# A routed feed-forward kernel: how many blocks of tokens fill the tiles that lead the work list

## Chip, cores and metric

The kernel runs on one core of a Trainium2 chip. The metric is device microseconds of one execution. Instruction names are those of the profile: PE is TensorE, DVE VectorE, ACT ScalarE, POOL GpSimd and SP SyncE.

## What is computed

The input is 16 x 512 tokens of 128 values. A layer is applied in three parts, each with a layer norm ahead of it and added to what it was given: half of a mixture-of-experts feed-forward, an attention, and half of the same feed-forward again.

```python
x = x + 0.5 * ffn(layernorm(x))
x = x + attn(layernorm(x))        # 4 key tiles of 128, softmax per tile, sum of weights divides
x = x + 0.5 * ffn(layernorm(x))

def ffn(x):                       # D = 128, F = 256, E = 8 experts, top 2
    scores = x @ router           # gates = sigmoid of the two largest scores, 0 elsewhere
    for e: out += (silu((x*gate_e) @ w_in[e]) * ((x*gate_e) @ w_sw[e])) @ w_out[e]
    return out + (silu(x @ w_in_sh.T) * (x @ w_sw_sh.T)) @ w_out_sh.T
```

## The kernel before

The 8192 tokens are 16 blocks (NB) of 512 tokens. Each feed-forward has two parts.

In the first part every block is normalised, scored and ranked. POOL then writes each token's row twice into a DRAM tensor, `pairs`, once for each of its two experts, by an indirect DMA for every 128 rows: 8 of these a block, 128 in all (line 463 in the first feed-forward, line 1222 in the second, where this work runs beside the attention). Every expert has a region of `pairs`, and rows stand in it in the order of the tokens. SP writes padding behind the last row of each region (line 360).

In the second part (`experts`) the rows are worked off in tiles of 256 rows of one expert. There are NT = 71 tiles. A tile's row in `pairs` and its expert come from a list that DVE works out on the chip (`dve_table_ends`, `dve_table_starts`, `dve_table_rows`). First stand the tiles that are sure to be full once the first HELD + 1 blocks are ranked, in the order in which the blocks fill them; then the other tiles that those blocks began; then, block by block, the tiles that later blocks begin. At least READY of the first kind exist whatever the routing is.

For every tile SP loads 256 rows from `pairs` (tile XS, in the first feed-forward a part of XTR; line 1012); ACT multiplies by the gate (line 1032), PE turns the tile (line 1104), ACT and DVE split it into a high and a low part (lines 1045 and 940), DVE copies the expert's weights (`weights`, a cast of 128 x 1024, line 928), PE does the up projections (lines 1095 to 1097), ACT and DVE the gated product (lines 1060 and 934), PE the down projection (line 1119), ACT takes the result out of PSUM (`send`, line 1052), and POOL scatters it to the DRAM tensor `results` with two indirect DMAs (line 989). XS has XB = 10 buffers: the load of tile i waits in SP's queue until the result rows of tile i - 10 have landed (`y_sent`). ACT works in program order: the gate of tile i + 3 stands ahead of the result of tile i - 1.

SP's queue holds one more wait, ahead of the load of tile READY:

```python
HELD = 2
READY = PER * (HELD + 1) - (E - 1)        # PER = 4 tiles a block: 5
...
if i == READY:
    for n, s in enumerate(sent):
        sp.wait_ge(s, SENT * len(range(n, NB, len(sent))))   # every scatter into pairs has landed
```

The loads ahead of it wait for the scatters of the first HELD + 1 blocks alone.

The two result rows of every token are summed block by block while the tiles go on. `quarter_place(u)` says after which tile a quarter of a block is complete, and `sum_place(b)` at which tile DVE sums block b; SP loads the quarters (lines 1144 and 1688) behind the load of tile quarter_place + 10, DVE sums at tile sum_place (lines 1149 and 1701) and adds to X one tile later (lines 1154 and 1708). In the second feed-forward the finished blocks are stored at `store_place(b)`, 16 halves of shared-expert tiles are woven in among the 71 tiles, and five blocks of the shared expert follow at the end.

```python
def quarter_place(u):
    return max(u + FIRST - 1, PER * HELD + FIRST - 1 + (3 * u + 3) // 4)   # FIRST = 11
def sum_place(b):
    return quarter_place(4 * b + 3) + 4
```

Of the kernel before, what the change touches and what calls it, by code (L numbers as in the profile page):

```python
# [40 lines left out]
def macaron(nc, batch, wq, bq, wk, bk, wv, bv, wo, bo, router, w_in_sh, w_out_sh, w_sw_sh,  # L41
# [16 lines left out]
    DUMMY = 8  # L58
    FIRST = E - 1 + TOPK * W // (2 * P)
    PER = TOPK * W // (2 * P)  # L60
    HELD = 2
    READY = PER * (HELD + 1) - (E - 1)
    NG = NB + 1
    assert NTAB <= P
# [22 lines left out]
    with ExitStack() as ctx:  # L87
        def sb(name, shape, dt=F32, mem=ctx):
            return mem.enter_context(nc.sbuf_tensor(name, shape, dt))
# [44 lines left out]
        tin = sb("tin", [P, 2, NG, E], I32)  # L134
        begun = sb("begun", [P, HELD + 2, E])
        opened = sb("opened", [P, NG + 1, E])
# [134 lines left out]
        def dve_table_ends(dve, st, ffn):  # L271
# [5 lines left out]
            st.settle()  # L277
            st.did(dve.tensor_scalar(tin[:, 0, 0, :], tfl[:, HELD, :], 0.0, None, ALU.add))
            st.did(dve.tensor_scalar(tin[:, 0, 1:NG, :], tfl[:, 0:NB, :], float(2 * P - 1), None, ALU.add))
            st.settle()  # L280
            st.did(dve.tensor_scalar(tin[:, 1, :, :], tin[:, 0, :, :], 8, None, ALU.arith_shift_right))
            st.settle()
            st.did(dve.tensor_copy(begun[:, :, :], tin[:, 1, 0:HELD + 2, :]))
            st.did(dve.tensor_copy(opened[:, HELD + 2:NG + 1, :], tin[:, 1, HELD + 1:NG, :]))
            st.settle()
            st.did(dve.tensor_tensor(opened[:, 1:HELD + 2, :], begun[:, 1:HELD + 2, :],
                                     begun[:, 0, :].unsqueeze(1).to_broadcast([P, HELD + 1, E]), ALU.min))
# [1477 lines left out]
```

## Time and profile before

| | us |
|---|---|
| median of 3 runs | 915.17 (913.69 to 920.29) |
| the profiled execution | 916.05 |
| its span, first to last instruction | 914.3 |
| mean granted TensorE clock of it | 0.95 |

The first `experts` stage lies from about 186 to 398 us of the span, the second from about 662 to 892 us. Times in rows count from the start of the span. In a row of the timeline the first two numbers are start and duration in us, and the bracket at the end is the idle time of the engine ahead of it and what ended it.

### The profile page before, as it was taken

The numbers are of one execution on the slowest core, as the hardware profiler recorded it, in microseconds if no ns is written. First come the engines' busy times: TensorE is split into PE (matmuls) and PEld (weight loads), VectorE is DVE, ScalarE is ACT, GpSimd is POOL, SyncE is SP. The second block draws the span as 40 slices with busy tenths as digits, with TensorE's granted clock in tenths as the row PEclk, the third lists the DMA queues.
The fourth block names the chain that finished last, engine by engine and source line by source line (L and its number), as shares of the span: only waits on it lengthen the run. The fifth ranks groups of instructions, "written<-read, shape, count | busy, mean of one in ns | idle before, by whom it ended". The sixth has DMA issues, their size and how long they took to land.

```text
span 914.3 us, 19543 instructions
## 1 busy us (share of the span) xinstructions
PE 817.6 (89%) x5765; PEld 721.4 (79%) x5765; DVE 674.9 (74%) x2191; ACT 573.6 (63%) x1670; POOL 607.7 (66%) x689
## 2 busy tenths in 40 slices
PE   3696877679998999979999999998799999999998
PEld 3475666579998899945777777777599999999997
DVE  6787865746667888836888899897766667777765
ACT  3422432137776677679989899873267667766662
POOL 3888888877777777730466767667656667666670
PEclk9787978889999999989999999998899999999999
DMA  9711111434355555420011111111443345555433
GB/s 243 207 48 49 46 46 49 91 92 111 100 154 149 157 148 142 124 70 1 24 36 37 40 39 42 36 40 45 88 109 91 83 135 164 166 165 144 141 96 101
DMA packets 114091, 88.02 MB, mean 96 GB/s; under 512 B 14595, under 2 KB 103302, under 8 KB 113990
## 3 DMA queue, kind: packets, MB, share of 16 engines
q1 hardware_dynamic: 95840, 51.09, 22.1%
q0 software_dynamic: 17280, 35.69, 12.0%
q8 instruction: 50, 0.82, 0.4%
q14 instruction: 51, 0.42, 0.2%
q10 hardware_dynamic: 870, 0.01, 0.1%
HBM read 43.68 MB, written 43.04 MB: 95 GB/s over the span
## 4 chain that ended last, share of the span: by engine, by line
PE 50%; POOL 30%; issue 9%; DMA 5%; DVE 3%; ACT 2%; SPq 0%; DVEq 0%; POOLq 0%; ACTq 0%
POOL pairs L463 14%; POOL results L989 10%; PE bank L1119 9%; PE bank L1567 5%; PE bank L1591 5%; PE bank L1095 5%; PE bank L1096 5%; PE bank L1097 5%; POOL pairs L1222 3%; PE bank L1577 3%; POOL PAY L454 3%; PE bank L1104 2%; PE bank L1556 2%; PE bank L1544 2%; DMA Y<-results 1%
## 5 line engine op out<-in xcount | busy, mean ns | idle before, releaser
L989 POOL DMA_INDIRECT results<-YO,XS x142 | 149.9, 1056 | 77.7 <-ACT YO L1052 39.9
L1222 POOL DMA_INDIRECT pairs<-PAY,POS x128 | 137.0, 1071 | 75.8 <-DVE POS L259 37.9
L1095 PE MATMUL bank<-round_b,round_a 128*128 128x256 f32 x568 | 172.6, 304 | 11.7 <-DVE round_a L928 10.6
L989 POOL DMA_INDIRECT results<-XTR x142 | 147.1, 1036 | 49.3 <-issue 40.2
L934 DVE TENSOR_TENSOR big<-bank,big 128x512 f32<-128x512 f32 x158 | 109.1, 690 | 87.8 <-PE bank L1097 85.4
L1097 PE MATMUL bank<-round_b,round_a 128*128 128x256 f32 x568 | 161.0, 283 | 0.0
L1096 PE MATMUL bank<-round_b,round_a 128*128 128x256 f32 x568 | 160.9, 283 | 0.0
L463 POOL DMA_INDIRECT pairs<-PAY,POS x128 | 128.3, 1003 | 40.5 <-issue 19.7
L1119 PE MATMUL bank<-WOE,big 128*128 x1136 | 151.2, 276 | 0.1
L1060 ACT ACTIVATE big<-bank 128x512 f32<-128x512 f32 x158 | 94.7, 599 | 75.1 <-PE bank L1097 75.0
L1119 PEld LDWEIGHTS bank<-WOE,big 128*128 128x128 f32 x1136 | 139.1, 193 | 0.6 <-issue 0.5
L1095 PEld LDWEIGHTS bank<-round_b,round_a 128*128 128x128 f32 x568 | 108.8, 192 | 13.7 <-DVE round_b L940 10.6
L1096 PEld LDWEIGHTS bank<-round_b,round_a 128*128 128x128 f32 x568 | 109.0, 192 | 0.0
L1097 PEld LDWEIGHTS bank<-round_b,round_a 128*128 128x128 f32 x568 | 108.7, 191 | 0.0
L928 DVE CAST round_a<-WE 128x1024 fp32r x142 | 99.3, 699 | 0.3 <-issue 0.3
L513 ACT ACTIVATE big<-bank 128x512 f32<-128x512 f32 x32 | 19.1, 596 | 115.4 <-PE bank L698 115.4
L1439 ACT ACTIVATE big<-bank,NM 128x128 f32<-128x128 f32 x256 | 90.9, 382 | 0.9 <-DVE NM L1246 0.9
L1591 PEld LDWEIGHTS bank<-V,PT 128*128 128x128 f32 x512 | 64.2, 198 | 6.7 <-issue 6.7
L1591 PE MATMUL bank<-V,PT 128*128 128x128 f32 x512 | 68.3, 283 | 0.0
L1567 PE MATMUL bank<-KT,QT 128*128 128x512 f32 x128 | 65.9, 598 | 2.3 <-ACT big L1439 2.1
L1045 ACT ACTIVATE round_b<-bank 128x256 fp32r<-128x256 f32 x142 | 54.6, 384 | 14.5 <-PE bank L1104 8.9
L940 DVE TENSOR_TENSOR round_b<-bank,round_b 128x256 fp32r<-128x256 f32 x142 | 59.2, 417 | 5.6 <-ACT round_b L1045 5.0
(240 smaller groups left out, 1814.9 us busy)
## 6 DMA issues: line engine op xcount, KB each, us to landing
XTR<-pairs SPq DMA_DIRECT2D x71, 130.0 KB
XS<-pairs SPq DMA_DIRECT2D x71, 130.0 KB
Y<-results SPq DMA_DIRECT2D x64, 128.0 KB
YF<-results SPq DMA_DIRECT2D x64, 128.0 KB
pairs<-PAY,POS POOLq DMA_INDIRECT x256, 2.4
out<-X SPq DMA_DIRECT2D x16, 256.0 KB, 3.0
results<-XTR POOLq DMA_INDIRECT x142, 2.6
results<-YO,XS POOLq DMA_INDIRECT x142, 2.4
```

Of the source, the lines that this page charges most:

```text
L463: pool.indirect_dma_start(pairs, bass.IndirectOffsetOnAxis(ap=POS[:, b % RB, j, c:c + 1], axis=0), PAY[:, b % RB, c, j, :], None).then_inc ...
L928: dve.tensor_copy(WX[:, n % 2, :, :].rearrange("p h f -> p (h f)"), WE[:, ds(e * 4 * F, 4 * F)]).then_inc(k["e_weights"], 1)
L934: dve.tensor_tensor(HT[:, n % 2, :], bank[4 + n % 2][:, :], SG[:, n % 2, :], ALU.mult)\
L989: pool.indirect_dma_start(results, bass.IndirectOffsetOnAxis(ap=XS[:, u, j, AT_DEST:AT_DEST + 1].bitcast(U32), axis=0), YO[:, u, j, :], No ...
L1060: act.activation(SG[:, i % 2, :], bank[2 + i % 2][:, :], ACT.Silu).then_inc(k["e_silu"], 1)
L1095: pe.matmul(ps, wl[:, w], hi, start=True, stop=False)
L1096: pe.matmul(ps, wh[:, w], lo, start=False, stop=False)
L1097: mm = pe.matmul(ps, wh[:, w], hi, start=False, stop=True)
L1119: mm = pe.matmul(chunk(bank[6 + n % 2], j), HT[:, n % 2, (2 * c + j) * P:(2 * c + j + 1) * P], w, start=(c == 0), stop=(c == FC - 1))
L1222: pool.indirect_dma_start(pairs, bass.IndirectOffsetOnAxis(ap=POS[:, b % AB, j, c:c + 1], axis=0), PAY[:, b % AB, c, j, :], None).then_inc ...
L1567: pe.matmul(bank[4 + a % 2][:, :], QT[:, b % 2, a * P:(a + 1) * P], KT[:, b % 2, :], start=True, stop=True).then_inc(s_made[a], 1)
L1591: mm = pe.matmul(chunk(bank[2], a), PT[:, a % 2, g * P:(g + 1) * P], V[:, b % 2, g, :], start=False, stop=(a == BT - 1 and g == G - 1))
```

## The change

One constant changes. HELD is 3 in place of 2, and with it READY = 4 x 4 - 7 = 9 in place of 5. Four blocks in place of three fill the leading tiles of each list. The sums of the result rows follow: `PER * HELD + FIRST - 1` is 22 in place of 18, so `sum_place(b)` goes from max(4b + 17, 3b + 25) to max(4b + 17, 3b + 29). Blocks 0 to 8 are summed 4 tiles later, blocks 9, 10 and 11 3, 2 and 1 tiles later, and blocks 12 to 15 where they were. Blocks 0 to 12 then stand 3 tiles apart; before, this held for blocks 0 to 8, and from there they stood 4 apart. `store_place` moves with the sums. Some small tiles of the list's arithmetic (`begun`, `opened`) change their number of columns by 8.

```diff
     DUMMY = 8
     FIRST = E - 1 + TOPK * W // (2 * P)
     PER = TOPK * W // (2 * P)
-    HELD = 2
+    HELD = 3
     READY = PER * (HELD + 1) - (E - 1)
     NG = NB + 1
     assert NTAB <= P
```

## Rows read from the trace of the kernel before

**Rows 1.** The page: busy time of each engine, and the chain that ended last.
```profile
PE 817.6 (89%) x5765; PEld 721.4 (79%) x5765; DVE 674.9 (74%) x2191; ACT 573.6 (63%) x1670; POOL 607.7 (66%) x689
...
PE 50%; POOL 30%; issue 9%; DMA 5%; DVE 3%; ACT 2%; SPq 0%; DVEq 0%; POOLq 0%; ACTq 0%
```

**Rows 2.** POOL's result scatters, 186 to 398 us: busy, mean ns | idle before.
```profile
L989 POOL DMA_INDIRECT results<-XTR x142 | 147.1, 1036 | 49.3 <-issue 40.2 <-ACT XTR L1052 9.0
```

**Rows 3.** Timeline of ACT, 180 to 225 us.
```profile
199.25 0.39 ACT L1052 ACTIVATE XTR<-bank 128x256 f32<-128x256 f32 x1 [0.22 <-PE bank L1119]
199.97 0.60 ACT L1060 ACTIVATE big<-bank 128x512 f32<-128x512 f32 x1 [0.33 <-PE bank L1097]
205.03 0.40 ACT L1032 ACTIVATE XTR<-XTR 128x128 f32<-128x128 f32 x1 [4.47 <-DMA XTR<-pairs]
...
207.54 0.39 ACT L1052 ACTIVATE XTR<-bank 128x256 f32<-128x256 f32 x1
...
210.08 0.39 ACT L1052 ACTIVATE XTR<-bank 128x256 f32<-128x256 f32 x1 [0.22 <-PE bank L1119]
```

**Rows 4.** Timeline of POOL, 201 to 300 us.
```profile
200.25 0.97 POOL L463 DMA_INDIRECT pairs<-PAY,POS  x1 [0.30 <-issue]
201.53 0.97 POOL L989 DMA_INDIRECT results<-XTR  x1 [0.30 <-issue]
...
206.54 1.06 POOL L989 DMA_INDIRECT results<-XTR  x1 [2.77 <-ACT XTR L1052]
207.91 1.34 POOL L989 DMA_INDIRECT results<-XTR  x1 [0.30 <-issue]
209.56 1.23 POOL L989 DMA_INDIRECT results<-XTR  x1 [0.30 <-issue]
...
212.37 0.97 POOL L989 DMA_INDIRECT results<-XTR  x1 [0.31 <-issue]
...
265.84 0.96 POOL L989 DMA_INDIRECT results<-XTR  x1 [0.30 <-issue]
```

**Rows 5.** The chain of work that ended last, 186 to 300 us: start, us, what.
```profile
200.25 2.28 DMA pairs<-PAY,POS
...
202.80 2.21 DMA XTR<-pairs
```

**Rows 6.** SP's queue: waits of 185 to 206 us (total, times, longest); timeline of 183 to 190 us.
```profile
SPq L1009 <- DMA pairs<-PAY,POS: 13.4, 2, 11.0
SPq L993 <- DMA pairs<-pad_rows: 5.8, 1, 5.8
...
186.30 2.70 SPq L1012 DMA_DIRECT2D XTR<-pairs  x5
```

**Rows 7.** Timeline of DVE: sums of blocks 0, 2, 8 and 12.
```profile
265.90 0.69 DVE L1149 TENSOR_TENSOR Y<-Y 128x512 f32<-128x512 f32 x1 [2.82 <-DMA Y<-results]
...
283.09 0.69 DVE L1149 TENSOR_TENSOR Y<-Y 128x512 f32<-128x512 f32 x1 [2.78 <-DMA Y<-results]
...
334.41 0.68 DVE L1149 TENSOR_TENSOR Y<-Y 128x512 f32<-128x512 f32 x1
...
378.79 0.69 DVE L1149 TENSOR_TENSOR Y<-Y 128x512 f32<-128x512 f32 x1 [1.51 <-DMA Y<-results]
```

**Rows 8.** Timeline of DVE: three of the weight casts.
```profile
199.15 0.68 DVE L928 CAST round_a<-WE 128x1024 fp32r x1
...
207.73 0.69 DVE L928 CAST round_a<-WE 128x1024 fp32r x1
...
212.53 0.68 DVE L928 CAST round_a<-WE 128x1024 fp32r x1
```

**Rows 9.** The second feed-forward: timelines of POOL and ACT; engines' busy time, 800 to 865 us.
```profile
663.32 0.96 POOL L1222 DMA_INDIRECT pairs<-PAY,POS  x1 [0.31 <-issue]
...
675.61 0.39 ACT L1032 ACTIVATE XG<-XS 128x128 f32<-128x128 f32 x1
...
800.00:865.00 65.00, 65.00 (x565) 65.00 (x564) 48.77 (x91) 45.48 (x117) 45.26 (x43) 1.00 0.55 152
```

## Prediction

> **What bounds the kernel now.** I read the page first. Its busy shares name PE, and its chain gives PE half of the span and POOL 30% [rows 1]; but shares mix stages, and the change touches two only: the two expert stages, where a list of 71 tiles is worked off. So the second view is POOL's groups within the first of them. 142 result scatters take 147.1 us there, and of 49.3 us idle ahead of them 40.2 is the 0.3 us of issue that stands before every one; only 9.0 us is waiting for ACT, issue included [rows 2]. POOL is all but full: two scatters and two issues are a tile's price. From 212.37 to 265.84 us 42 scatters follow each other, so one costs 53.47 / 42 = 1.273 us and a tile 2.546 us [rows 4]. ACT hands over results 2.54 us apart (207.54 to 210.08) [rows 3]. POOL and the path through PE have the same pace, POOL a tile's beginning later.
>
> The third view is the timeline about the start of that stage, where the wait that the change moves is. ACT finishes the gate product of tile 2 at 200.57 and then stands 4.47 us until 205.03, for rows of `pairs` [rows 3]. Tile 5 is what it waits for: two gate scalings a tile stand ahead, and SP had issued five loads by 189.0 [rows 6]. SP itself stood 13.4 us at the wait ahead of tile READY [rows 6]. The chain says what ended it: the last of the scatters into `pairs`, issued at 200.25, landed 2.28 us later, the load went off at 202.80 and landed after 2.21 us, at 205.01 [rows 5]. Because ACT runs in order, the result of tile 1, which stands behind that scaling, came late too, and POOL, done with tile 0, stood 2.77 us until 206.54 [rows 4].
>
> **The change, part by part.** *The wait moves from tile 5 to tile 9 (first feed-forward).* Tiles 5 to 8 load straight behind tile 4. Five loads took 2.70 us, 0.54 each [rows 6], so the ninth is issued by about 191.2. None meets a buffer still in use, since nine is under the ten buffers. Tile 9 still waits for the last scatter and lands at 205.0. ACT asks for tile 5 at 200.57, so for tile 9 at 200.57 + 4 x 2.54 = 210.7: it comes 5.7 us early, and nothing behind it on SP is late.
>
> What is it worth? What is late next is POOL. It ends the scatters into `pairs` at 201.22 and begins results at 201.53 whatever the list says [rows 4]. Without the stall it goes on at 2.546 us a tile, and reaches tile 3 at 201.53 + 6 x 1.273 = 209.17, where before it was there at 212.37 [rows 4]: 3.20 us. Of these 2.47 are the idle time less the usual issue, and 0.09 + 0.37 + 0.26 that three scatters took 1.06, 1.34 and 1.23 in place of 0.97. PE's side agrees: tile 0's result was ready at 199.64 [rows 3]; three tiles on that is 207.26, against 210.47 before, 3.21 us. Results are ready 1.9 us ahead of POOL at tile 3 in both. The low bound of the gain is the idle time alone, 2.5 us, if the three scatters are as slow again.
>
> The three long scatters have a cause that shows in the rows. The one at 207.91 (1.34) met a weight cast of DVE that began at 207.73 and ran to 208.42; the one at 212.37 (0.97) met one that began 0.16 us after it, and lost nothing [rows 4, 8]. So what counts is where in the scatter the cast falls. After the change the next cast after 199.15 comes at 199.15 + 2.54 = 201.69 [rows 8], again 0.16 us behind POOL's start at 201.53. I therefore take the short durations, and 3.2 us.
>
> The Trainium skill has a rule here (SBUF — State Buffer, "Who interferes with whom"): a VectorE copy or cast in a two-port mode takes a port pair that GpSimd needs to write descriptors, and whoever comes second is blocked until the first has ended. The row at 207.91 agrees with that; the one at 212.37 shows that an overlap can be free. It speaks against the change where it removes an accidental good position, and that is a rival below.
>
> *Four more tiles ahead of the first sum.* Sums now start at tile 29 and stand 3 tiles apart up to tile 65. What does a sum cost? From block 0 to block 8 there were 8 intervals of 3 tiles in 334.41 - 265.90 = 68.51 us, 8.56 each, 0.93 over 3 x 2.546. From block 8 to 12 there were 4 intervals of 4 tiles in 44.38 us, 11.10 each, 0.91 over 4 x 2.546 [rows 7]. A sum costs the same at either spacing; DVE waits for the rows to come back, the loop through PE, ACT and POOL is late with it, and it is paid per sum. Between tiles 25 and 65 there were 12 intervals and there are 12 after, in other places: 40 x 2.546 + 12 x 0.92 either way, a change of about zero. The four converted intervals bound it: were each to cost a whole wait like that of 283.09 (2.78 us [rows 7]), it would be 4 x (2.78 - 0.92) = 7.4 us more; were the first two long waits (2.82 and 2.78) to vanish, 5.6 us less. I take zero, because eight dense intervals in a row are in the trace and did not grow.
>
> SP's queue moves with it: the quarter loads of blocks 0 to 11 pass one to four tile loads. They stay behind the load of tile quarter_place + 10 and four tiles ahead of their sum, so the relation that sets DVE's wait is unchanged.
>
> *The list's arithmetic.* Three small DVE steps change by 8 columns. They lie under SP's 5.8 us at the padding [rows 6]; without that cover they would cost hundredths. Zero.
>
> *Attention.* It starts when the first expert stage lets PE and ACT go and keeps its own pace, so it starts and ends 3.2 us earlier.
>
> *Second feed-forward.* The last scatter into `pairs` is issued at 663.32, and the first woven half stands as the sixth item, so ACT asks for tile 5 only at 675.61 and does not wait for it [rows 9]; the wait that moves was hidden. Zero at that place; if the four extra loads delay the first tiles' rows, a few tenths. PE is busy for the whole of 800 to 865 us, DVE 48.77 of 65 [rows 9], so the denser sums have room. Stores move by at most four tiles and stay ahead of the same last blocks.
>
> The sum: -3.2 us, all in the first feed-forward. The profiled execution took 916.05 (span 914.3 and 1.75 around it) and should take 912.85, span 911.1. It stood 0.88 above the median of the runs, so against the median of 915.17 I predict 912.0.
>
> **The rivals.** *The gain does not arrive.* Nine loads in a burst delay the last scatters, or ACT still stalls at another tile, or POOL's stall comes back at the first sum. For it: POOL is full, so any later wait counts. Against it: 5.7 us of margin, and the scatters that ran beside the first five loads lost nothing. Time 915.2, chance 0.10. That the list does not do what it says is part of it.
>
> *Sums packed to tile 65 cost more.* Each of the four converted intervals pays a full wait: +7.4 - 3.2, time 919.4. Against it: eight such intervals at 8.56 us. Chance 0.09.
>
> *The first waits on sums shrink*, because the lag of POOL at tile 29 differs from that at tile 25: up to -5.6 - 3.2, at half of it 909.2. Chance 0.09.
>
> *The casts fall on the scatters (slower).* Place: the 28 tiles between the start and the first sum. If the cast begins before the scatter as at 207.73, each tile pays 0.37 us: 28 x 0.37 = 10.4, less 3.2, time 922.4. It decides once the cast stands a few tenths off the 0.16 us that I worked out. Against it: every lost tenth moves POOL later against the cast, so a bad position should not last. Chance 0.03. By the skill's rule named above alone, every overlap would cost, and this rival would be the forecast; the free overlap at 212.37 is why it is not.
>
> **How the numbers follow.** The forecast, 912.0 within about 1 us, has 0.68; the last hundredth goes to what I have not thought of. 908.5 to 917.5 takes in the forecast, the lost gain, half of the shrunken waits and a part of dearer sums, some 0.83 with the spread of the runs (913.69 to 920.29). A measurement of this kernel tells about 1%, 9 us, from no change: below 906.0 I put 0.03, above 924.3 0.03, between 0.94.
>
> **What would show it.** Right: ACT has no stall near 205 us, POOL's scatters run from 201.5 us without a gap, its tile 3 is at about 209.2, DVE's first sum (tile 29) at about 265.9 - 3.2 + 10.2 = 272.9, and sums 8.5 us apart up to block 12, which ends about 3 us before 378.8. In the second stage nothing moves but the places of the sums. Wrong: casts that stretch scatters ahead of tile 29, waits of DVE on result rows that add up to much more or less than before, or a stall at tile 9.

## The result, and the profile after

The changed kernel took 912.15 us in the median of 16 runs (908.5 to 916.56). The kernel before, run beside it, took 918.05 (16 runs, 912.85 to 920.54). The ratio is 0.9955 with a 95% interval of 0.9938 to 0.9971: 4.1 us less (2.7 to 5.7), where 3.2 were forecast. The medians differ by more, 5.9 us: the runs of the kernel before lie in two groups, 7 from 912.85 to 915.17 and 9 from 917.87 to 920.54, and its median falls in the upper one. By the 1% that the prediction gives a measurement this is no change; the interval alone says that it is a small gain.

The profiled execution of the changed kernel took 912.12 us, with a span of 910.2. The page gives the engines' busy times (answering to [rows 1]) and the chain that ended last; POOL's share of the chain fell from 30% to 27%, and that of DMA from 5% to 3%.

```profile
PE 815.8 (90%) x5765; PEld 720.0 (79%) x5765; DVE 673.3 (74%) x2191; ACT 573.0 (63%) x1670; POOL 606.4 (67%) x689
...
PE 54%; POOL 27%; issue 7%; DVE 5%; DMA 3%; ACT 3%; SPq 0%; DVEq 0%; POOLq 0%; ACTq 0%
```

The result scatters of the first expert stage, as a group, 186 to 398 us (answers to [rows 2]): as long as before, but with 46.1 us of idle time in place of 49.3, 6.2 of it behind ACT in place of 9.0.

```profile
L989 POOL DMA_INDIRECT results<-XTR x142 | 147.3, 1037 | 46.1 <-issue 39.9 <-ACT XTR L1052 6.2
```

POOL's timeline about the start of that stage (answers to [rows 4]): the last scatter into `pairs`, then the result scatters; the one at 208.50 is the first of tile 3.

```profile
199.58 0.97 POOL L463 DMA_INDIRECT pairs<-PAY,POS  x1 [0.30 <-issue]
200.85 0.97 POOL L989 DMA_INDIRECT results<-XTR  x1 [0.30 <-issue]
202.13 0.97 POOL L989 DMA_INDIRECT results<-XTR  x1 [0.30 <-issue]
...
208.50 0.97 POOL L989 DMA_INDIRECT results<-XTR  x1 [0.30 <-issue]
```

ACT's timeline there (answers to [rows 3]): its first gate scaling, and the results of tiles 0 and 1. Of the stall of 4.47 us nothing is left.

```profile
189.61 0.99 ACT L1032 ACTIVATE XTR<-XTR 128x128 f32<-128x128 f32 x3 [3.06 <-DMA XTR<-pairs]
...
197.30 0.39 ACT L1052 ACTIVATE XTR<-bank 128x256 f32<-128x256 f32 x1 [0.22 <-PE bank L1119]
199.85 0.39 ACT L1052 ACTIVATE XTR<-bank 128x256 f32<-128x256 f32 x1 [0.22 <-PE bank L1119]
```

DVE's timeline: a weight cast, and the sums of blocks 0, 8 and 12 (answers to [rows 7, 8]).

```profile
202.29 0.68 DVE L928 CAST round_a<-WE 128x1024 fp32r x1
...
272.11 0.69 DVE L1149 TENSOR_TENSOR Y<-Y 128x512 f32<-128x512 f32 x1 [3.91 <-DMA Y<-results]
...
339.33 0.73 DVE L1149 TENSOR_TENSOR Y<-Y 128x512 f32<-128x512 f32 x1 [0.33 <-DMA Y<-results]
...
374.83 0.69 DVE L1149 TENSOR_TENSOR Y<-Y 128x512 f32<-128x512 f32 x1 [1.76 <-DMA Y<-results]
```

From POOL's first result scatter to that of tile 3 it is 208.50 - 200.85 = 7.65 us; before it was 212.37 - 201.53 = 10.84 [rows 4]. This distance is called d below: it holds the whole price of the early wait, and it doesn't depend on when the stage starts (here 0.68 us earlier, which is none of the change's doing). Attention's first table load on ACT, the mark for the end of the stage, came at 388.95 after 392.24.

### The profile page after: what moved, and what is told of

Same layout as the page of the kernel before. It is cut to its first block, busy times and chain, and to the rows that moved or that the text cites. A ratio compares the mean times of both kernels' runs of the same rounds, so it can differ in the third digit from the quotient of the medians.

```text
span 910.2 us, 19543 instructions
## 1 busy us (share of the span) xinstructions
PE 815.8 (90%) x5765; PEld 720.0 (79%) x5765; DVE 673.3 (74%) x2191; ACT 573.0 (63%) x1670; POOL 606.4 (67%) x689
## 4 chain that ended last, share of the span: by engine, by line
PE 54%; POOL 27%; issue 7%; DVE 5%; DMA 3%; ACT 3%; SPq 0%; DVEq 0%; POOLq 0%; ACTq 0%
POOL pairs L463 14%; POOL results L989 10%; PE bank L1119 10%; PE bank L1591 6%; PE bank L1567 5%; PE bank L1095 5%; PE bank L1096 5%; PE bank L1097 5%; PE bank L1577 3%; POOL PAY L454 3%; PE bank L1104 2%; PE bank L1556 2%; DMA results<-XTR 2%; PE bank L1544 2%; PE bank L1533 1%
## 5 line engine op out<-in xcount | busy, mean ns | idle before, releaser
L989 POOL DMA_INDIRECT results<-XTR x142 | 147.3, 1037 | 46.1 <-issue 39.9
```

What stands on the lines that cost most here:

```text
L989: pool.indirect_dma_start(results, bass.IndirectOffsetOnAxis(ap=XS[:, u, j, AT_DEST:AT_DEST + 1].bitcast(U32), axis=0), YO[:, u, j, :], No ...
```

## The experiments

All kernels are the changed one but for the edit shown, unless the text says that the edit is to the kernel before.

**The wait alone is put back.** With the new list and the new places of the sums, the loads from tile 5 on wait again.

```diff
-    READY = PER * (HELD + 1) - (E - 1)
+    READY = 5
```

> The list of nine leading tiles and the later sums stay; SP waits for all scatters ahead of tile 5 again, in both stages. Theory (the wait's place is the whole change): ACT stalls at tile 5 again, POOL idles 2 to 2.8 us ahead of its third result scatter, and from its first result scatter to that of tile 3 it takes 10 to 11 us in place of 7.65 us; the time is that of the kernel before, ratio 0.998 to 1.002. Rival (the later sums bring the gain): the stall comes back but the ratio stays near 0.9955.

Measured: 917.1 us, ratio 0.9976 (0.9950 to 1.0001). The stall came back, as expected; the ratio fell just below the expected 0.998, and its interval overlaps that of the changed kernel, so the times alone don't show that the wait is the whole change. POOL's timeline, 201 to 214 us of this run:

```profile
201.47 0.97 POOL L989 DMA_INDIRECT results<-XTR  x1 [0.30 <-issue]
...
206.44 1.06 POOL L989 DMA_INDIRECT results<-XTR  x1 [2.73 <-ACT XTR L1052]
...
213.30 0.97 POOL L989 DMA_INDIRECT results<-XTR  x1 [1.61 <-ACT XTR L1052]
```

ACT's results of tiles 2 and 3 in the same run:

```profile
208.38 0.39 ACT L1052 ACTIVATE XTR<-bank 128x256 f32<-128x256 f32 x1 [0.85 <-PE bank L1119]
...
212.64 0.39 ACT L1052 ACTIVATE XTR<-bank 128x256 f32<-128x256 f32 x1 [0.60 <-PE bank L1119]
```

And PE's timeline there:

```profile
205.95 0.69 PE L1104 MATMUL bank<-ident,XTR 128*128 128x128 f32 x2 [4.08 <-ACT XTR L1032]
206.43 1.92 PE L1119 MATMUL bank<-WOE,big 128*128 x8
...
208.57 0.41 PE L1097 MATMUL bank<-round_b,round_a 128*128 128x256 f32 x1
208.78 0.41 PE L1095 MATMUL bank<-round_b,round_a 128*128 128x256 f32 x1
```

The gap of POOL comes back where it was (2.73 us, [rows 4]: 2.77). Behind it stands a second, of 1.61, that the profile of before did not have. PE had stood 4.08 us, and its next matmuls started 0.21 us apart (208.57 to 208.78) and not 0.12 as elsewhere: the lower of the clock's two levels, 1.2 GHz. Results came 212.64 - 208.38 = 4.26 us apart in place of 2.54, and POOL had to wait again at tile 3. Here d is 11.83. The granted clock of 203 to 212 us says the same in one number; the windows view (us, busy time of PE, PEld, DVE, ACT, POOL, granted clock, DMA share, GB/s) of this run:

```profile
203.00:212.00 9.00, 6.05 (x29) 6.05 (x30) 3.55 (x7) 4.50 (x13) 5.05 (x5) 0.62 0.53 134
```

and of the changed kernel, where PE did not stand:

```profile
203.00:212.00 9.00, 9.00 (x80) 9.00 (x79) 5.34 (x10) 7.04 (x19) 6.87 (x8) 1.00 0.41 112
```

**The wait one tile later than it was.** Is all of the distance from 5 to 9 needed?

```diff
-    READY = PER * (HELD + 1) - (E - 1)
+    READY = 6
```

> As the changed kernel, but SP waits ahead of tile 6. Theory (POOL is what is late; it has two tiles of result scatters ahead of it by then): ACT stalls 1 to 3 us at tile 6, POOL's gaps stay at 0.30 us or grow by less than 0.5 us, and the whole gain stays, ratio 0.994 to 0.997. Rival (each tile let through is worth its part): a quarter of the gain, ratio 0.998 to 1.000.

Measured: 914.75 us, ratio 0.9964 (0.9940 to 0.9989). ACT stands at tile 6 for 3.79 us, longer than the 1 to 3 expected, and POOL sees little of it. ACT's row, then POOL's:

```profile
204.47 0.40 ACT L1032 ACTIVATE XTR<-XTR 128x128 f32<-128x128 f32 x1 [3.79 <-DMA XTR<-pairs]
```

```profile
205.98 1.06 POOL L989 DMA_INDIRECT results<-XTR  x1 [0.82 <-ACT XTR L1052]
207.34 1.35 POOL L989 DMA_INDIRECT results<-XTR  x1 [0.30 <-issue]
208.99 1.23 POOL L989 DMA_INDIRECT results<-XTR  x1 [0.31 <-issue]
```

POOL loses 0.82 - 0.30 = 0.52 us to the gap, and the rest up to d = 8.62, 0.97 us above the changed kernel, to the two long scatters at 205.98 and 207.34 (1.06 and 1.35 in place of 0.97). The backlog of results ahead of POOL covers most of an ACT stall of 3.8 us once that stall stands one tile later.

**The sums alone.** The kernel before, with its list and its wait, and only the places of the sums changed:

```diff
-    return max(u + FIRST - 1, PER * HELD + FIRST - 1 + (3 * u + 3) // 4)
+    return max(u + FIRST - 1, PER * (HELD + 1) + FIRST - 1 + (3 * u + 3) // 4)
```

> The list, the wait at tile 5 and all else of the kernel before; only the sums stand where the changed kernel has them. Theory (a sum costs the same at either spacing): ratio 0.998 to 1.002, first result scatters as before, sums of blocks 0 and 12 about 102 to 104 us apart. Rival (dense sums up to tile 65 cost a full wait each): 4 to 8 us slower, ratio 1.004 to 1.009. Rival (the later sums bring the gain): 0.9955.

Measured: 916.13 us, ratio 0.9974 (0.9952 to 0.9995), just below the expected 0.998 again; the rival of dearer sums (1.004 or more) is out. The profiled execution was the longest of its twelve (921.51); POOL has both gaps again, with d at 11.53:

```profile
206.59 1.06 POOL L989 DMA_INDIRECT results<-XTR  x1 [2.92 <-ACT XTR L1052]
...
212.96 0.97 POOL L989 DMA_INDIRECT results<-XTR  x1 [1.11 <-ACT XTR L1052]
```

From the sum of block 0 to that of block 12 it took 107.49 us, which missed the 102 to 104 expected; in the windows view the granted clock among the sums was below 1 in two stretches:

```profile
290.00:320.00 30.00, 25.22 (x192) 24.89 (x191) 22.60 (x58) 16.90 (x44) 20.68 (x19) 0.89 0.54 150
...
350.00:375.00 25.00, 22.37 (x178) 22.05 (x178) 20.78 (x52) 15.53 (x41) 17.20 (x18) 0.93 0.52 144
```

That the clock is what made the sums dearer here is not shown (the profile of before had 0.95 over 260 to 290 us, and 112.89 us in all), and one execution, the longest of twelve, can't price them. Its timed runs and those of the first experiment agree on a ratio near 0.9975, about 2 us, with intervals that reach to zero or almost.

**The second stage as before.** Only there the wait stays at tile 5.

```diff
-    if i == READY:
+    if i == (5 if ffn else READY):
```

> As the changed kernel, but in the second feed-forward SP waits ahead of tile 5 again. Theory (that wait was hidden): no stall of ACT at tile 5 of the second stage, ratio 0.994 to 0.997 as the changed kernel. Rival (part of the gain came from the second stage): ratio 0.997 to 1.000.

Measured: 911.89 us, ratio 0.9944 (0.9917 to 0.9971). ACT asks for tile 5 of that stage without a wait:

```profile
670.63 0.39 ACT L1032 ACTIVATE XG<-XS 128x128 f32<-128x128 f32 x1
```

So no part of the effect is seen to come from the wait in the second stage; the interval of the ratio alone would leave room for some 2 us.

**A sum one tile later.** Rows get one more tile to come back, for blocks 0 to 12.

```diff
-    return quarter_place(4 * b + 3) + 4
+    return quarter_place(4 * b + 3) + (5 if b < 13 else 4)
```

> The changed kernel, with blocks 0 to 12 summed one tile later still, so that the result rows have 2.54 us more to come back. Theory (POOL is all but full, waits of DVE on the rows are mostly taken up by it): those waits fall from 15.7 us to under 5 us, but only POOL's idle time on ACT goes (6.2 us with its issue, some 3 us without), ratio to the kernel before 0.9920 to 0.9955. Rival (the waits themselves are the cost, PE idles 10.8 us in the stretch of sums): 8 to 11 us less than the changed kernel, ratio 0.984 to 0.988.

Measured: 908.84 us, ratio 0.9904 (0.9880 to 0.9928), about 8.8 us below the kernel before and the best of all that compute the whole result. POOL's scatters as a group, and DVE's waits on rows:

```profile
L989 POOL DMA_INDIRECT results<-XTR x142 | 148.1, 1043 | 43.3 <-issue 39.6 <-ACT XTR L1052 3.7
```

```profile
DVE Y L1149 <- DMA Y<-results: 12.0, 7, 2.5
```

The same waits in the changed kernel (total, times, longest):

```profile
DVE Y L1149 <- DMA Y<-results: 15.7, 11, 3.9
```

Block 0 to block 12 took 99.65 us in place of 102.72. It was expected that the waits would fall below 5 us; they didn't, and 7 are left of 11. The ratio lies between the two expected ranges: the gain on the changed kernel, 0.0051 or 4.7 us, is more than the theory gave and less than the rival did. The idle time of POOL's scatters fell by 46.1 - 43.3 = 2.8 us and their busy time rose by 0.8; where the rest of the 4.7 us lies is open.

**Small casts.** In the first stage, from the third tile on, DVE rounds 8 of the 1024 columns of an expert's weights: the experts there compute with weights of others. It takes away the time of the cast, and the matmuls stay.

```diff
-  dve.tensor_copy(WX[...], WE[:, ds(e * 4 * F, 4 * F)])...
+  few = 4 * F if ffn or i < 2 else 8
+  dve.tensor_copy(WX[...][:, 0:few], WE[:, ds(e * 4 * F, few)])...
```

> The changed kernel, but in the first stage DVE copies 8 of 1024 weight columns from the third tile on, so the weights used there are not those of the tile's expert. Theory (the casts stretch the scatters that they overlap): all 142 scatters of the first stage take about 0.97 us, POOL's busy time in it falls from 147.3 to about 138 us, and the time falls by 5 to 9 us. Rival (long scatters have another cause, DVE's sums or DMA traffic): scatters beside sums still take 1.1 to 1.4 us and busy time stays above 143 us.

Measured: 906.6 us, ratio 0.9880 (0.9849 to 0.9911). POOL's group (the code is one line longer) and DVE's waits on rows:

```profile
L990 POOL DMA_INDIRECT results<-XTR x142 | 140.6, 990 | 46.4 <-issue 29.1 <-ACT XTR L1053 17.4
```

```profile
DVE Y L1150 <- DMA Y<-results: 14.5, 11, 3.8
```

The scatters are 147.3 - 140.6 = 6.7 us shorter (about 9 were expected), and the time is some 6.9 us below the changed kernel. DVE waits for rows as before. Block 0 to block 12 took 95.42 us.

**The kernel before with sums one tile later.** It parts the two effects: the list and its wait as before, the sums by the edit above, both shown against the changed kernel:

```diff
-    HELD = 3
+    HELD = 2
...
-    return quarter_place(4 * b + 3) + 4
+    return quarter_place(4 * b + 3) + (5 if b < 13 else 4)
```

> The kernel before (HELD = 2, wait at tile 5) with blocks 0 to 12 summed one tile later, so the stall at tile 5 stays and the rows have more time to come back. Theory (the two are separate costs): the stretch from the first result scatter to that of tile 3 is 10.5 to 12 us, POOL has no gap over 0.5 us among the sums, and the time lies 3 to 5 us above the 908.8 us of the changed kernel with sums one tile later, ratio 0.993 to 0.9965. Rival (slack at the sums takes up the early stall): ratio 0.990 as there.

Measured: 912.56 us, ratio 0.9948 (0.9927 to 0.9969). POOL has the two early gaps, d is 11.53, and behind them no idle time ahead of a scatter that is put down to ACT is over 0.31 us:

```profile
205.12 1.05 POOL L989 DMA_INDIRECT results<-XTR  x1 [2.70 <-ACT XTR L1052]
...
211.71 0.97 POOL L989 DMA_INDIRECT results<-XTR  x1 [1.33 <-ACT XTR L1052]
```

Against 0.9904 with the new list this is 0.0044, 4.0 us: the change is worth the same with either place of the sums, and the difference of d, 11.53 - 7.65 = 3.88 us, is nearly all of it.

**The cast ahead of `low`.** It tests the rival of a bad position: DVE issues the cast of a tile ahead of the step that stood before it.

```diff
-    low(i + 2)
     if i + 2 and not is_half(i + 2):
         weights(i + 2)
+    low(i + 2)
```

> The changed kernel with DVE's weight cast issued ahead of the low-part subtraction in place of behind it, so the cast begins some 0.34 us earlier against POOL's scatter, in the position in which a scatter took 1.34 us. Theory (a lost tenth moves POOL against the cast, so a bad position ends itself): one to three long scatters ahead of the first sum, then 0.97 us again, time within 2 us of the changed kernel. Rival (each of the 28 tiles ahead of the first sum pays 0.37 us): POOL falls back by 10 us up to the first sum and the time rises by 7 to 10 us.

Measured: 913.22 us, ratio 0.9956 (0.9939 to 0.9974), as the changed kernel; d is 7.65. The expected long scatters did not come. POOL's timeline, and the cast of DVE that belongs to its second row:

```profile
198.66 1.23 POOL L463 DMA_INDIRECT pairs<-PAY,POS  x1 [0.30 <-issue]
...
204.03 0.97 POOL L989 DMA_INDIRECT results<-XTR  x1 [0.31 <-issue]
```

```profile
204.19 0.68 DVE L928 CAST round_a<-WE 128x1024 fp32r x1
```

The cast again begins 0.16 us behind the scatter. It was a scatter into `pairs` that was stretched (1.23), ahead of the first result: the position was reached by then. So the rival was not put to the test among the result scatters; what is shown is that the bad position did not last until them.

**The kernel before, four more times.** One profiled run each, for how much d and the rest vary.

> The kernel before, unchanged, for one more profile. Its runs spread from 913.5 to 922.8 us. Theory (the stall at tile 5 lets the clock fall in some executions, and sums stall at other places): in an execution near 914 the stretch from the first result scatter to that of tile 3 takes about 10.8 us, in one near 920 about 11.8 us, and the rest of the difference lies between the first and the thirteenth sum. Rival (spread from elsewhere): the attention or the second stage differs by more than 2 us.

> As before_again_a: the same kernel, a further profile, the same two theories.

> The kernel before once more, for a profile of an execution above 918 us. Theory (sums and the clock after stalls): the distance from the first to the thirteenth sum is 115 us or more there, against 112 to 113 in the three profiles between 912 and 916. Rival: the attention or the second stage is longer by 2 us or more.

> The kernel before a last time, with the same two theories as before_again_c: above 918 us, 115 us or more from the first to the thirteenth sum, or a longer attention or second stage.

Measured: 912.3, 915.11, 914.85 and 918.85 us, with d of 10.87, 10.62, 11.69 and 11.86. The last one's POOL rows show the second gap, as in the first experiment:

```profile
206.44 1.05 POOL L989 DMA_INDIRECT results<-XTR  x1 [2.88 <-ACT XTR L1052]
...
213.18 0.97 POOL L989 DMA_INDIRECT results<-XTR  x1 [1.36 <-ACT XTR L1052]
```

What goes with a long d and with a short one is seen in PE's clock. The windows view (columns as above) of the fourth run, and then of the first:

```profile
186.00:199.00 13.00, 10.39 (x86) 9.74 (x86) 7.52 (x13) 7.25 (x19) 10.79 (x14) 1.00 0.35 95
...
206.00:209.00 3.00, 3.00 (x15) 2.99 (x16) 2.37 (x5) 2.00 (x6) 2.26 (x2) 0.50 0.67 162
```

```profile
186.00:199.00 13.00, 10.75 (x76) 10.34 (x77) 7.07 (x13) 6.72 (x18) 10.86 (x12) 0.87 0.37 98
...
206.00:209.00 3.00, 3.00 (x28) 3.00 (x27) 1.74 (x4) 2.40 (x6) 2.39 (x3) 1.00 0.25 72
```

PE's first matmul after the stall, in the fourth run and in the first:

```profile
205.94 0.69 PE L1104 MATMUL bank<-ident,XTR 128*128 128x128 f32 x2 [4.25 <-ACT XTR L1032]
```

```profile
203.75 0.44 PE L1104 MATMUL bank<-ident,XTR 128*128 128x128 f32 x2 [2.90 <-ACT XTR L1032]
```

In the fourth run the clock is full ahead of the stall, PE is done sooner and stands longer (4.25 us), and works at 0.50, the 1.2 GHz level, when it goes on. In the first the slow time lies ahead of the stall (0.87 over 186 to 199 us), where POOL's scatters into `pairs` hide it; PE stands 2.90 us and goes on at 2.4 GHz.

Block 0 to block 12 took 111.72 to 112.29 us in all four (112.89 in the profile before). The expectation for a long execution, 115 or more there, was wrong: the fourth was long and had 112.28. The rival, a spread from elsewhere, is borne out in part: from the last scatter into `pairs` of the second feed-forward to the end of the span it took 250.98 us in the profile before and 248.63, 252.51, 251.11 and 252.03 in these four, up to 3.9 us apart, while attention and what follows it, up to that scatter, took 270.15 to 271.08 in all five. What makes the second stage longer or shorter was not followed up.

## Why the prediction was right, and where it was not

**The number: close in part by luck.** 912.0 was 3.2 us below a median of 3 runs, 915.17. Beside the changed kernel the kernel before took 918.05, so a median of 912.15 means a gain of more than 3.2 us: 4.1 by the ratio.

**The moved wait: right in place and mechanism.** No stall of ACT, no gap of POOL, d 7.65 where 7.64 was worked out. Putting the wait back brought stall and gap back; in the second stage it brought no stall, as argued from [rows 9]. The five profiles of the kernel before have a mean d of (10.84 + 10.87 + 10.62 + 11.69 + 11.86) / 5 = 11.18, which puts the gain at 11.18 - 7.65 = 3.5 us. The end of the stage agrees: attention's table load stood at 392.24, 390.84, 390.11, 391.11 and 394.92 (mean 391.84) in the kernel before, and at 388.95, 388.71, 387.22 and 388.89 (388.44) in the four kernels that moved it and kept the sums of the change: 3.4 us. With the sums of the change and the wait at tile 5 it stood later still, at 395.25 and 398.14, each in one long execution (918.92 and 921.51 us). Most of the measured 4.1 (2.7 to 5.7) is this term.

**The term was sized from one execution.** The 3.2 us hold for an execution of the kind of the first of the four above, and the profile of before is one: granted clock 0.87 over 186 to 199 us, PE idle 2.86 us, then a clock of 1.00. Its windows view (columns as above), then PE's first matmul behind the stall:

```profile
186.00:199.00 13.00, 10.47 (x75) 9.82 (x73) 6.66 (x12) 6.42 (x17) 10.79 (x14) 0.87 0.36 97
```

```profile
206.05 0.44 PE L1104 MATMUL bank<-ident,XTR 128*128 128x128 f32 x2 [2.86 <-ACT XTR L1032]
```

Of the eight profiles with the wait at tile 5 only these two are so. In the six others PE stood 4.08 to 5.78 us and the clock was low behind it. In one of the six (the second of the four, 0.74 over 206 to 209 us) d was still 10.62; in five, with 0.50 there, d was 11.53 to 11.86 (mean 11.69), and POOL had its second gap of 1.1 to 1.6 us. The three short ones have a mean of 10.78. So the stall's own price is 10.78 - 7.65 = 3.1 us, and with the clock that is low behind it 4.0. The prediction did not look for this. That the second gap goes with the low clock is shown in these rows; what decides on which side of the stall the low level falls is not.

**Margin.** 5.7 us were claimed for tile 9. In the changed kernel its load was issued at 202.08; the one load of 201 to 206 us whose landing the trace gives took 3.3 us, which puts tile 9 at about 205.4 (an estimate). ACT scaled it from 208.69 on, earlier than the 210.7 worked out, since tile 0's result was ready at 197.69 and not at 199.64. So the margin was about 3.3 us, and enough. The wait at tile 6 shows how little would have done: one tile later, and 2.2 of the 3.2 us are there.

**The four more tiles ahead of the first sum: zero, near enough.** After the change block 0 to block 12 took 102.72 us for 36 tiles, (102.72 - 36 x 2.546) / 12 = 0.92 for a sum, the same as before. That the two agree to the hundredth is chance: three more kernels with the change's sums and the wait moved took 101.61, 100.46 and 101.71 (0.73 to 0.84 a sum), and the four further profiles of the kernel before 0.82 to 0.87. By the means of the four and the five profiles the sums cost 9.97 us after and 10.36 before: the forecast of zero holds within about half a microsecond. The rival of dearer sums (919.4) is out. The two kernels with later sums and the wait at tile 5 timed at about 0.9975, and so a gain of some 2 us from the places alone is not excluded; no trace shows where it would lie. Nor was the timed gain of moving the wait alone, with the sums where the change has them, clear of noise (0.9976 to 0.9955, some 2 us): the size of the wait's term rests on d, and on the pair with later sums (4.0 us). The timed runs of the kernel before also reach 922.75, while none of its five profiles passed 918.85: what the longest runs hold was not seen, and stays open.

**What a sum costs: the reason was half right.** The prediction gave 0.92 us to DVE's wait for rows. With rows one tile more on their way it is (99.65 - 91.66) / 12 = 0.67; with small casts and the waits as they were, (95.42 - 91.66) / 12 = 0.31. By these single executions (four with the change's sums gave 0.73 to 0.92) the larger part is the casts, which stretch POOL's scatters once sums disturb DVE's order. Ahead of the first sum, with a cast in every tile, 56 scatters took 54.3 us, 0.969 each; between 271 and 375 us 74 took 80.0, 1.081 each. The forecast of zero did not depend on the reason, since the number of sums was the same.

**The rival of a bad position: rightly small.** The 0.16 us of the prediction came out as 0.09 to 0.17 ahead of the first sum, and as 0.10 to 0.20 in the first rows with DVE's steps in the other order. The number itself was luck in part: it was worked out from a cast at 199.15 for POOL's first result scatter, while the casts of the changed kernel lie on the second scatter of each tile (202.13). That a lost tenth moves POOL until the cast lies well, as was argued, is what the stretched scatter ahead of the first result shows. By the Trainium skill (SBUF — State Buffer, "Who interferes with whom") whoever of VectorE's two-port cast and GpSimd comes first has the shared ports for its whole instruction, and the other is blocked. The small casts agree with a block (6.7 us of stretch gone); the cast at 202.29, 0.16 us behind a scatter, does not: it took 0.68 us and the scatter 0.97, as they do alone. The trace decides that such an overlap is free. In other positions the scatter or the cast was stretched; the last section has the figures.

**The rival of a gain that does not arrive: out.** SP's timeline of the changed kernel shows the nine loads in a row (start, us, count):

```profile
186.36 5.98 SPq L1012 DMA_DIRECT2D XTR<-pairs  x9
```

ACT's first scaling in the kernel before:

```profile
188.65 0.69 ACT L1032 ACTIVATE XTR<-XTR 128x128 f32<-128x128 f32 x2 [1.75 <-DMA XTR<-pairs]
```

From the first load to ACT's first scaling it took 189.61 - 186.36 = 3.25 us, and with the five loads of the kernel before 188.65 - 186.30 = 2.35. That is no price of the longer burst: with nine loads the kernels with later sums, with small casts and with the cast ahead of `low` took 2.44, 2.39 and 2.52, and with five the other profiles took 2.42 to 3.00. Tile 0's result was ready at 197.69, and POOL only came to it at 200.85, so that some 3 us more of delay would have been hidden under POOL's scatters into `pairs`.

## What to carry to other kernels

Price a stall at the engine that is full, not at the one that stands: here ACT's 4.5 us cost POOL 3.1, and one tile later 3.8 us cost it 1.0, because the backlog ahead of POOL covered the rest. Take a stall's price from several executions, since TensorE's clock can be low behind it, and then more is paid than the stall. Where a step repeats per tile, look at what runs beside it before its cost is put down to the wait that the trace names.

## What the hardware showed that was not expected

- The same wait left PE idle for 2.9 us at a granted clock of 1.00 behind it in two of eight executions, and for 4.1 to 5.8 us in six, with 0.50 to 0.74 behind it: a PE that was slow ahead of the stall lost less by it.
- In the first stage of the changed kernel a weight cast of 0.68 us that began 0.05 to 0.17 us behind a scatter of 0.97 us cost neither of them anything. One that began 0.08 to 0.25 us ahead of a scatter stretched it to 1.28 to 1.45: it ended 0.84 to 0.85 us behind the cast's end. One that began 0.27 to 0.31 behind stretched it to 1.07 to 1.11: it ended 0.11 to 0.12 us behind the cast's end. Casts that began 0.55 to 0.74 behind took 0.72 to 0.92 themselves beside a scatter of 0.97.
